# Transposes of the identity in TensorE's early waits: a retention-attention and FP4-FFN block on 8 cores

## The chip, the cores and the metric

One Trainium2 chip, all 8 NeuronCores of it (cores 0 to 3 are one die, 4 to 7 the other). Each core computes one of the eight sequences by itself; nothing is exchanged between cores. The metric is the device time of the slowest core, in microseconds. Engines are named as in the profile: PE is TensorE's matmul, PEld its weight load, DVE VectorE, ACT ScalarE, POOL GpSimd, SP SyncE, which issues the DMAs.

## What is computed

The input X has 8 sequences of 1024 tokens with 256 features, all float32. Layernorm gives xn, and the output is X plus an attention branch and a feed-forward branch, both fed by xn:

```python
xn = layernorm(X)
# attention: 8 heads of 32, no softmax; D is a decay gamma_h ** (s - t), causal
Q, K, V = rope_scaled(xn @ W_Q), rope_scaled(xn @ W_K, inverse scale), xn @ W_V
Y = ((Q @ K.T) * D) @ V
Yn = per_head_norm(Y) * gn_weight + gn_bias
attn = (silu(xn @ W_G) * Yn) @ W_O
# feed-forward: every operand is rounded to a 4-bit grid in blocks of 16
q = fp4_quant_dequant        # block scale = max|x| / 6, nearest of 0, .5, 1, 1.5, 2, 3, 4, 6
h = silu(q(xn) @ q(w_gate).T) * (q(xn) @ q(w_up).T)          # 704 wide
out = X + attn + q(h) @ q(w_down).T
```

## The kernel before

The kernel is written engine by engine: each engine has its own list of steps in an order written out by hand, and the steps wait for each other through semaphores. The 1024 tokens of a core are eight tiles of 128; `start`, `first_step`, `second_step`, `step(i)` for i from 3 to 6, and `finish` are the stages of every engine's list. Products that need more than one pass are split into a high and a low part of each operand, and three matmuls (high by high, high by low, low by high) are summed in PSUM (`product`, L1503 to L1505).

All that matters here lies in `start`, in which the weights are prepared while they arrive:

- TensorE first waits for the identity matrix from a DMA (`ident_landed`), then `wake` (L1515) transposes the identity 44 times into PSUM bank 1. Nothing reads the result.
- `centre_qkvg(0)` and `centre_qkvg(1)` (L1755) multiply the weights of q and k by a centring matrix, eight matmuls of 128x512, once those weights have landed. ScalarE copies each result out as a high part (L1323).
- `turn(0)` (L1722) transposes three blocks of weight part 0 of the gate and up weights into bank 0. It waits until that part has been rounded to the 4-bit grid: DVE finds block maxima (L763), GpSimd divides (L551), ScalarE and DVE round (L1280, L782, L789), and GpSimd scales back (L565, `rescale`).
- ScalarE copies the turned part out as its high part (L1293, `high_part`); TensorE then subtracts that from the bank by a matmul with the negated identity (`turn_rest`, L1733), and ScalarE copies the rest as the low part (L1299).
- `turn(1)` does the same for the other half, and `turn_x(0)` (L1548) turns the quantised x of tile 0, when DVE has written it (L841).
- Then come `centre_qkvg(2)` and `(3)` (L1750 and L1755, for v and g; (2) writes bank 5, (3) bank 0), the residues of the centred weights (`qkvg_rest_of`, L1764), further parts, `project_qk(0)` and so on.

In TensorE's list a step waits at its first instruction, and everything behind it waits with it. Bank 5 is not written or read by any engine before `centre_qkvg(2)`, whose first matmul starts it anew.

Of the kernel before, what the change touches and what calls it, by code (L numbers as in the profile page):

```python
# [35 lines left out]
P = 128  # L36
# [57 lines left out]
def block_kernel(nc, x, xT, w_qkg_d, w_v_d, w_o, gn_d, w_gu_d, w_down_d, waves_d, causal_d, ident_d, by_head_d,  # L94
# [3 lines left out]
    with ExitStack() as ctx:  # L98
        def sb(name, shape, dt=F32):
            return ctx.enter_context(nc.sbuf_tensor(name, shape, dt))  # L100
# [22 lines left out]
        ident = sb("ident", [P, P])  # L123
# [78 lines left out]
        bank = [banks[:, n, :] for n in range(8)]  # L202
# [212 lines left out]
        def weight_group(m):  # L415
            n, k = divmod(m, 2)
            if n < GU_PARTS:
                cols = GU_COLS[n]
                return w_gu_hi[:, k, cols], w_gu_lo[:, k, cols], lambda b: b[:, 0:cols.stop - cols.start]
            a, z = ((0, 4), (4, KF))[k]  # L420
            cols = slice((n - GU_PARTS) * P, (n - GU_PARTS + 1) * P)
            return w_dn_hi[:, a:z, cols], w_dn_lo[:, a:z, cols], lambda b: tiles(b[:, 0:(z - a) * P])
# [1077 lines left out]
        def _(pe):  # L1500
            def product(out, hi, lo, w_hi, w_lo, k, start=False, stop=False):

                pe.matmul(out, hi[:, k], w_hi[:, k], start=start, stop=False)  # L1503
                pe.matmul(out, hi[:, k], w_lo[:, k], start=False, stop=False)  # L1504
                return pe.matmul(out, lo[:, k], w_hi[:, k], start=False, stop=stop)  # L1505

            def times_both(b_sum, part, both, start=False):

                pe.matmul(b_sum, part, both[:, 0, :], start=start, stop=False)  # L1509
                return pe.matmul(b_sum, part, both[:, 1, :], start=False, stop=False)  # L1510

            def wake():

                for _ in range(WAKE):
                    pe.transpose(b_qk[:, 0:P], ident[:], ident[:])  # L1515

            def project_qk(t):

                if t == 0:
                    pe.wait_ge(qkvg_low, 2)  # L1520
                pe.wait_ge(x_low, t + 1)
                for k in range(KD):
                    ins = product(b_qk, xT_hi[:, t], xT_lo[:, t], w_qkvg_hi[:, :, 0:2 * D], w_qkvg_lo[:, :, 0:2 * D],
                                  k, start=k == 0, stop=k == KD - 1)
                ins.then_inc(qk_ready, 1)
# [14 lines left out]
            def turn_x(t):  # L1540

                pe.wait_ge(x_quant, t + 1)
                if t == 1:
                    pe.wait_ge(w_rounded[3], 2)
                if t == 2:
                    pe.wait_ge(w_low, 9)
                for k in range(KD):
                    ins = pe.transpose(b_xT[:, k * P:(k + 1) * P], xq[:, k * P:(k + 1) * P], ident[:])  # L1548
                ins.then_inc(x_turned, 1)

            def gate_up(n, t, ready):

                if n == 0:
                    pe.wait_ge(xT_low, t + 1)
                if t == 0:
                    pe.wait_ge(w_low, 2 * n + 2)
                if n == 2 and t == 0:
                    pe.wait_ge(qkvg_low_aside, 1)
                if n == 0 and t >= 1:
                    pe.wait_ge(yT_copy, t)  # L1560
                if t >= 2 and n == 1:
                    pe.wait_ge(hT_low1, t - 1)
                if t >= 2 and n == 2:
                    pe.wait_ge(hT_low0, t - 1)
                for k in range(KD):
                    ins = product(b_gu[GU_PARTS - 1 - n], xqT_hi, xqT_lo, w_gu_hi[:, :, GU_COLS[n]], w_gu_lo[:, :, GU_COLS[n]],
                                  k, start=k == 0, stop=k == KD - 1)
                ins.then_inc(ready, 1)
# [127 lines left out]
            def sources(m):  # L1696

                n, k = divmod(m, 2)
                first = PARTS[n].start
                if n < GU_PARTS:  # L1700
                    return [raw[:, t * D + k * P:t * D + (k + 1) * P] for t in range(first // D, PARTS[n].stop // D)]
                if k == 0:
                    return [raw[:, first + j * P:first + (j + 1) * P] for j in range(4)]
                return [raw[:, first + 4 * P:first + 5 * P], w_last[:, n - GU_PARTS, :]]

            def turn(m):

                n, k = divmod(m, 2)
                pe.wait_ge(w_rounded[n], 3)
                if n >= GU_PARTS and k == 1:  # L1710
                    pe.wait_ge(w_doubled, n - GU_PARTS + 1)
                before = [q for q in range(m) if HIGH_BANK[q] == HIGH_BANK[m]]
                if before:
                    pe.wait_ge(w_low, before[-1] + 1)
                if m == 3:
                    pe.wait_ge(xT_low, 1)
                if m == HIGH_ASIDE:
                    pe.wait_ge(qkvg_low, 3)
                if m == 8:
                    pe.wait_ge(kv_add, 1)  # L1720
                for j, src in enumerate(sources(m)):
                    ins = pe.matmul(bank[HIGH_BANK[m]][:, j * P:(j + 1) * P], src, ident[:], start=j == 0, stop=True,  # L1722
                                    is_transpose=True, skip_group_check=True)
                ins.then_inc(w_turned, 1)

            def turn_rest(m):

                hi, lo, shaped = weight_group(m)
                if m == HIGH_ASIDE:
                    pe.wait_ge(w_high_aside, 1)  # L1730
                else:
                    pe.wait_ge(w_high, m + 1 - (m > HIGH_ASIDE))
                pe.matmul(shaped(bank[HIGH_BANK[m]]), ident_neg[:], hi, start=False, stop=True,  # L1733
                          skip_group_check=True).then_inc(w_rest, 1)

            def centre_qkvg(m):

                c, k = divmod(m, KD)
                b = bank[CENTRE_BANK[m]]
                if c == 0:  # L1740
                    pe.wait_ge(qk_landed, 16)
                    pe.wait_ge(centre_ready, 2)
                else:
                    pe.wait_ge(g_landed, 16)
                    pe.wait_ge(by_head_landed, 16)
                    pe.wait_ge(v_centred, KD)
                    if CENTRE_BANK[m] == HIGH_BANK[0]:
                        pe.wait_ge(w_low, 1)
                    for j in range(KD):
                        pe.matmul(b[:, j * P:(j + 1) * P], w_v[:, j, k * P:(k + 1) * P], by_head[:], start=j == 0, stop=True,  # L1750
                                  skip_group_check=True)
                cols = b if c == 0 else b[:, D:]
                own = slice(0, 2 * D) if c == 0 else slice(2 * D, 3 * D)
                for r in range(KD):
                    ins = pe.matmul(cols, centre[:, int(r != k), :], w_qkg[:, r, own], start=c == 0 and r == 0, stop=True,  # L1755
                                    skip_group_check=True)
                ins.then_inc(qkvg_centred, 1)

            def qkvg_rest_of(m):

                c, k = divmod(m, KD)
                pe.wait_ge(negated, 1)
                pe.wait_ge(qkvg_high, m + 1)
                pe.matmul(bank[CENTRE_BANK[m]], ident_neg[:], w_qkvg_hi[:, k, c * 2 * D:(c + 1) * 2 * D], start=False,  # L1764
                          stop=True, skip_group_check=True).then_inc(qkvg_rest, 1)

            def start():

                wake()
                centre_qkvg(0)  # L1770
                centre_qkvg(1)
                turn(0)
                turn_rest(0)
                turn(1)
                turn_x(0)
                centre_qkvg(2)
                qkvg_rest_of(0)
                turn_rest(1)
                qkvg_rest_of(1)
                centre_qkvg(3)  # L1780
                turn(2)
                qkvg_rest_of(2)
                turn(3)
                project_qk(0)
                turn_rest(2)
                turn_rest(3)
                qkvg_rest_of(3)
                turn(4)
                turn(5)
                gate_up(0, 0, gu_c_ready)  # L1790
                turn_rest(4)
# [107 lines left out]

            pe.wait_ge(ident_landed, 16)  # L1900
            start()
            first_step()
            second_step()
# [14 lines left out]

HIGH_ASIDE = 5

WAKE = 44

HIGH_BANK = [0, 7, 7, 6, 2, 5, 0, 0, 6, 0]
CENTRE_BANK = [1, 4, 5, 0]
# [40 lines left out]
```

## Time and profile before

| | before |
|---|---|
| device time, median of 3 runs (lowest to highest) | 142.82 us (142.59 to 143.28) |
| device time of the profiled execution | 142.86 us |
| its span, first to last instruction, core 7 (slowest) | 141.1 us |
| spans of the eight cores | 137.9 to 141.1 us |
| PE, PEld busy | 92%, 78% of the span |
| DVE, ACT, POOL busy | 85%, 56%, 68% of the span |
| chain that ended last, by engine | PE 69%, DVE 12%, DMA 8%, SP's queue 5% |

Times in the rows are microseconds from the first instruction of the core. "Granted clock" is the share of TensorE's full clock of 2.4 GHz that was granted, as a mean over a stretch or over the span; 0.50 is 1.2 GHz. In a timeline, what stands in square brackets is the idle time of the engine ahead of the group, and what ended it. The end of a matmul in these rows is modelled: matmuls overlap, so a group can be shown as ending a little after the next one has begun.

### The profile page before, as it was taken

Reading aid. Unit: us, or ns where it says so; the run is one execution under the profiler, and the core shown is the slowest. Engines: PE = TensorE matmul, PEld = TensorE weight load, DVE = VectorE, ACT = ScalarE, POOL = GpSimd, SP = SyncE. Lnnn points to the kernel's source line nnn. Section 1 sums busy time; section 2 is a strip of 40 time slices with the busy share of each in tenths; the row PEclk is TensorE's granted clock in tenths of the full one; section 3 lists DMA queues with packets and bytes.
Section 4 is the critical chain, followed back from the end, with each engine's and each line's share of the span. In section 5 each row is a group of like instructions: output and inputs, shape, how many; then the busy total and the mean of one; then the engine's idle time right before and its main releaser. Section 6 shows DMA issues by size and latency. Waiting matters only on the chain.

```text
span 141.1 us, 3039 instructions; the slowest of 8 cores (137.9 to 141.1 us)
## 1 busy us (share of the span) xinstructions
PE 129.9 (92%) x1148; PEld 109.9 (78%) x1148; DVE 120.0 (85%) x258; ACT 78.6 (56%) x200; POOL 95.4 (68%) x113
## 2 busy tenths in 40 slices
PE   0996779999999999999999999999999999998792
PEld 0993268797788887888888888898888888886691
DVE  0288989499989879999898999889988988999881
ACT  4204895977786887627473845665553705265140
POOL 1459789488999896993777497569738853477500
PEclk9999977999999999999999999999999999999999
DMA  3799999995000000001000100010001001000002
GB/s 98 159 258 336 290 341 341 318 261 200 30 0 2 5 0 5 0 0 37 5 0 0 42 0 0 0 44 0 0 9 35 0 0 40 2 0 30 12 0 74
DMA packets 6030, 10.48 MB, mean 74 GB/s; under 512 B 640, under 2 KB 4352, under 8 KB 5888
## 3 DMA queue, kind: packets, MB, share of 16 engines
q1 hardware_dynamic: 5872, 10.23, 23.7%
q8 instruction: 9, 0.15, 0.4%
q10 hardware_dynamic: 144, 0.07, 0.2%
q14 instruction: 5, 0.04, 0.1%
HBM read 9.24 MB, written 1.05 MB: 73 GB/s over the span
## 4 chain that ended last, share of the span: by engine, by line
PE 69%; DVE 12%; DMA 8%; SPq 5%; ACT 2%; issue 2%; DVEq 0%
PE banks L1503 11%; PE banks L1505 11%; PE banks L1504 10%; DMA by_head<-const_by_head_dram 8%; PE banks L1509 6%; PE banks L1510 4%; PE banks L1589 4%; PE banks L1606 2%; PE banks L1574 2%; PE banks L1755 2%; PE banks L1677 2%; PE banks L1722 2%; SPq L430 1%; PE banks L1648 1%; PE banks L1643 1%
## 5 line engine op out<-in xcount | busy, mean ns | idle before, releaser
L1503 PE MATMUL banks<-w_gu_hi,xqT_hi 128*128 128x512 f32 (+1 forms) x48 | 18.8, 392 | 0.3 <-ACT yT L1253 0.3
L1505 PE MATMUL banks<-w_gu_hi,xqT_lo 128*128 128x512 f32 (+1 forms) x48 | 18.0, 375 | 0.0
L1504 PE MATMUL banks<-w_gu_lo,xqT_hi 128*128 128x512 f32 (+1 forms) x48 | 17.9, 372 | 0.0
L606 POOL TENSOR_TENSOR h_quot<-h,h_inv 128x704 f32<-128x704 f32 x7 | 9.7, 1392 | 11.8 <-DVE h_inv L881 11.6
L593 POOL TENSOR_TENSOR qk<-qk_cos,qk_sin 128x512 f32<-128x512 f32 x8 | 11.1, 1392 | 4.5 <-DVE qk_cos L853 4.5
L1503 PE MATMUL banks<-w_qkvg_hi,xT_hi 128*128 128x512 f32 x32 | 13.5, 420 | 0.0
L618 POOL TENSOR_TENSOR rstd<-var_eps,power 128x9 f32<-128x9 f32 x7 | 12.8, 1827 | 0.5
L1505 PE MATMUL banks<-w_qkvg_hi,xT_lo 128*128 128x512 f32 x32 | 12.6, 394 | 0.0
L1504 PE MATMUL banks<-w_qkvg_lo,xT_hi 128*128 128x512 f32 x32 | 12.5, 391 | 0.0
L1509 PE MATMUL banks<-w_dn_both,hT_hi 128*128 128x256 f32 x42 | 11.5, 297 | 0.0
L1515 PE MATMUL banks<-ident 128*128 128x128 f32 x44 | 7.6, 356 | 3.8 <-DMA ident<-const_ident_dram 3.8
L551 POOL TENSOR_TENSOR raw<-raw,w_inv 128x1024 f32<-128x1024 f32 (+2 forms) x5 | 8.1, 1629 | 4.0 <-DVE w_inv L776 3.9
L1510 PE MATMUL banks<-w_dn_both,hT_hi 128*128 128x256 f32 x42 | 10.8, 281 | 0.0
L600 POOL TENSOR_TENSOR gate_gn<-gate,gn 128x512 f32<-128x512 f32 x8 | 10.4, 1294 | 0.1
L1503 PEld LDWEIGHTS banks<-w_gu_hi,xqT_hi 128*128 128x128 f32 x48 | 9.0, 188 | 1.7 <-issue 0.7
L1515 PEld LDWEIGHTS banks<-ident 128*128 128x128 f32 x44 | 7.3, 191 | 3.8 <-DMA ident<-const_ident_dram 3.8
L1505 PEld LDWEIGHTS banks<-w_gu_hi,xqT_lo 128*128 128x128 f32 x48 | 9.0, 188 | 1.3
L1504 PEld LDWEIGHTS banks<-w_gu_lo,xqT_hi 128*128 128x128 f32 x48 | 9.1, 189 | 1.0
L848 DVE SCALAR_TENSOR_TENSOR qk_sin<-banks,rstd,waves 128x512 f32<-128x512 f32 x8 | 6.0, 748 | 3.9 <-PE banks L1505 3.9
L565 POOL TENSOR_TENSOR raw<-raw,w_scale 128x1024 f32<-128x1024 f32 (+2 forms) x5 | 8.1, 1628 | 0.4
L1509 PEld LDWEIGHTS banks<-w_dn_both,hT_hi 128*128 128x128 f32 x42 | 7.9, 188 | 0.5
L1510 PEld LDWEIGHTS banks<-w_dn_both,hT_hi 128*128 128x128 f32 x42 | 7.9, 188 | 0.3
(172 smaller groups left out, 413.0 us busy)
## 6 DMA issues: line engine op xcount, KB each, us to landing
waves<-const_waves_dram SPq DMA_DIRECT2D x1, 2304.0 KB, 15.8
x_in<-in_x_dram SPq DMA_DIRECT2D x8, 128.0 KB, 10.4
raw<-in_w_gu_dram SPq DMA_DIRECT2D x2, 512.0 KB, 9.2
xT_in<-in_xT_dram SPq DMA_DIRECT2D x8, 128.0 KB, 9.7
out_dram<-y_out SPq DMA_DIRECT2D x8, 128.0 KB, 1.8
waves<-const_waves_dram SPq DMA_DIRECT2D x2, 384.0 KB, 11.9
raw<-in_w_down_dram SPq DMA_DIRECT2D x2, 352.0 KB, 10.9
w_qkg<-in_w_qkg_dram SPq DMA_DIRECT2D x1, 512.0 KB, 9.5
```

What stands on the lines that cost most here:

```text
L551: pool.tensor_tensor(blocks(raw[:, cols]), blocks(raw[:, cols]), spread(w_inv[:, at]), ALU.mult).then_inc(w_divided, 1)
L565: pool.tensor_tensor(blocks(raw[:, cols]), blocks(raw[:, cols]), spread(w_scale[:, at]), ALU.mult).then_inc(w_rounded[n], 1)
L593: pool.tensor_tensor(qk[:], qk_cos[:], qk_sin[:], ALU.add).then_inc(rope_add, 1)
L600: pool.tensor_tensor(gate_gn[:, t % 2, :, :], gate[:].unsqueeze(1).broadcast_to([P, 2, D]), gn[:], ALU.mult).then_inc(gate_scaled, 1)
L606: pool.tensor_tensor(blocks(h_quot[:]), blocks(h[:]), spread(h_inv[:]), ALU.mult).then_inc(h_divided, 1)
L618: pool.tensor_tensor(rstd[:, (t + 3) % RING, 0:1 + H], var_eps[:], power[:], ALU.pow).then_inc(rstd_ready, 1)
L1503: pe.matmul(out, hi[:, k], w_hi[:, k], start=start, stop=False)
L1504: pe.matmul(out, hi[:, k], w_lo[:, k], start=False, stop=False)
L1505: return pe.matmul(out, lo[:, k], w_hi[:, k], start=False, stop=stop)
L1509: pe.matmul(b_sum, part, both[:, 0, :], start=start, stop=False)
L1510: return pe.matmul(b_sum, part, both[:, 1, :], start=False, stop=False)
L1515: pe.transpose(b_qk[:, 0:P], ident[:], ident[:])
```

## The change

The number of transposes in `wake` goes from 44 to 50. A new helper `keep_awake(n)` issues n more transposes of the identity, into bank 5 instead of bank 1; it is called with 7 behind the centring of q and k (ahead of `turn(0)`), with 4 between `turn(0)` and `turn_rest(0)`, and with 2 between `turn(1)` and `turn_x(0)`. No other engine's list changes, and no wait is added.

```diff
+            def keep_awake(n):
+
+                for _ in range(n):
+                    pe.transpose(bank[SPARE_BANK][:, 0:P], ident[:], ident[:])
...
                 wake()
                 centre_qkvg(0)
                 centre_qkvg(1)
+                keep_awake(7)
                 turn(0)
+                keep_awake(4)
                 turn_rest(0)
                 turn(1)
+                keep_awake(2)
                 turn_x(0)
...
-WAKE = 44
+WAKE = 50
+SPARE_BANK = 5
```

## Rows read from the trace of the kernel before

**Rows 1.** The page's first line, span in us:

```profile
span 141.1 us, 3039 instructions; the slowest of 8 cores (137.9 to 141.1 us)
```

**Rows 2.** Span and mean granted TensorE clock of each core:

```profile
core 0: 137.9 us, clock 1.000
core 1: 139.3 us, clock 1.000
core 2: 138.1 us, clock 1.000
core 3: 139.0 us, clock 1.000
core 4: 140.1 us, clock 0.988
core 5: 137.9 us, clock 1.000
core 6: 139.4 us, clock 0.988
core 7: 141.1 us, clock 0.988
```

**Rows 3.** Timeline of PE, core 7: start, duration, instructions, [idle before]:

```profile
12.60 3.70 PE L1755 MATMUL banks<-w_qkg,centre 128*128 128x512 f32 x8 [1.22 <-DMA w_qkg<-in_w_qkg_dram]
17.00 0.55 PE L1722 MATMUL banks<-ident,raw 128*128 128x128 f32 x3 [0.70 <-POOL raw L565]
18.13 0.44 PE L1733 MATMUL banks<-w_gu_hi,ident_neg 128*128 128x384 f32 x1 [0.58 <-ACT w_gu_hi L1293]
...
19.23 0.64 PE L1548 MATMUL banks<-ident,xq 128*128 128x128 f32 x2 [0.32 <-DMA by_head<-const_by_head_dram]
```

**Rows 4.** PE timelines: cores 1, 3, 4 (two rows each), then 5, 6:

```profile
12.82 3.70 PE L1755 MATMUL banks<-w_qkg,centre 128*128 128x512 f32 x8 [1.92 <-DMA w_qkg<-in_w_qkg_dram]
16.87 0.55 PE L1722 MATMUL banks<-ident,raw 128*128 128x128 f32 x3 [0.35 <-POOL raw L565]
...
11.94 3.70 PE L1755 MATMUL banks<-w_qkg,centre 128*128 128x512 f32 x8 [1.13 <-DMA w_qkg<-in_w_qkg_dram]
16.57 0.55 PE L1722 MATMUL banks<-ident,raw 128*128 128x128 f32 x3 [0.93 <-POOL raw L565]
...
11.51 3.70 PE L1755 MATMUL banks<-w_qkg,centre 128*128 128x512 f32 x8 [0.84 <-DMA w_qkg<-in_w_qkg_dram]
16.68 0.55 PE L1722 MATMUL banks<-ident,raw 128*128 128x128 f32 x3 [1.47 <-POOL raw L565]
...
15.47 0.55 PE L1722 MATMUL banks<-ident,raw 128*128 128x128 f32 x3 [0.54 <-POOL raw L565]
...
15.92 0.55 PE L1722 MATMUL banks<-ident,raw 128*128 128x128 f32 x3 [1.23 <-POOL raw L565]
```

**Rows 5.** Windows, core 7, PE: stretch, busy (instructions), granted clock, DMA share, GB/s:

```profile
18.00:19.00 1.00, 0.77 (x4) 1.00 0.92 318
19.00:20.00 1.00, 0.77 (x3) 0.66 1.01 339
...
21.00:22.00 1.00, 1.00 (x3) 0.50 1.09 366
```

**Rows 6.** Chain that ended last, core 7: start, duration, what:

```profile
20.96 1.71 PE banks L1755 x4
...
23.83 0.87 PE banks L1755 x4
24.70 0.44 PE banks L1722 x4
```

**Rows 7.** Windows, core 7, L1515 alone: stretch, PE, PEld (instructions), clock, DMA, GB/s:

```profile
5.00:6.00 1.00, 1.00 (x7) 1.00 (x6) 1.00 0.62 150
...
10.00:11.00 1.00, 1.00 (x12) 1.00 (x11) 1.00 0.90 274
```

## The prediction

> **What bounds the kernel now.** I read the cores first, then the chain of waits of the slowest core, then TensorE's own timeline up to 30 us, core by core. The time is that of the slowest core, core 7. Its span is 141.1 us [rows 1], and the profiled execution took 142.86 us, so 1.76 us lie outside the span; the shown runs' median, 142.82, is practically the same, and I take the sum against 142.86.
>
> The cores do the same work on the same amount of data, and still their spans differ by 3.2 us [rows 2]. Two things make that difference. The reader is to look for them in the start of `turn(0)`, the first three transposes of weight part 0 (L1722): 17.00 us on core 7 [rows 3], and between 15.47 and 16.87 on five others [rows 4]. Subtract it from each core's span:
> - cores at full clock: core 1 139.3 - 16.87 = 122.43, core 3 139.0 - 16.57 = 122.43, core 5 137.9 - 15.47 = 122.43 [rows 2, 4];
> - cores whose mean granted clock is 0.988: core 4 140.1 - 16.68 = 123.42, core 6 139.4 - 15.92 = 123.48, core 7 141.1 - 17.00 = 124.10 [rows 2 to 4].
>
> So, first, when weight part 0 is ready decides when a core may begin (`turn(0)` waits for GpSimd's rescaling, L565, which nothing on TensorE feeds). Second, from there every core needs 122.45 us, plus 1.0, 1.0 and 1.65 us on the three cores whose clock fell. That is a fixed surcharge for the fall, and it isn't made up again up to the end, because TensorE is the bound of most of what follows.
>
> On core 7 the windows show where it happens: the granted clock is 1.00 in 18 to 19 us, 0.66 in 19 to 20, and 0.50 in 21 to 22 [rows 5], that is, the lower of its two levels, 1.2 in place of 2.4 GHz, from about 19.3 on. The chain shows that TensorE's work is then the path: the same step, four centring matmuls of 128x256 (L1755), takes 1.71 us from 20.96 and 0.87 from 23.83 [rows 6]. What did the engine do before the fall? It waited 0.70 us ahead of `turn(0)`, 0.58 ahead of the residue of part 0 and 0.32 ahead of `turn_x(0)`, with three transposes or one matmul between two waits [rows 3]. These are the very places that the change fills. Cores 1, 3 and 5 have such waits too [rows 4] and kept their clock, so the length of the waits alone doesn't decide it; I can't say from the trace which core is hit in the next execution, only that three of eight were here.
>
> **The change, part by part.** It removes and moves nothing, adds no wait and no DMA, and passes no other queue; it adds 19 transposes of the identity to TensorE's queue, into a bank that nobody reads before `centre_qkvg(2)` overwrites it. One transpose costs 0.44 / 4 = 0.11 us at the upper clock [rows 6], and double that, 0.22, at the lower one, since the step above doubled.
>
> Its benefit: if the clock stays up, core 7 loses its 1.65 us and ends at 17.00 + 122.45 = 139.45; core 4 ends at 16.68 + 122.45 = 139.13, and core 6 at 138.37. Next in line is core 1, at 139.3 [rows 2].
>
> Its costs, from what sits behind the new instructions on the in-order engine:
> - *Six more at first*: 6 x 0.11 = 0.66 us. Behind them `centre_qkvg(0)` waits for the q and k weights anyway: 1.22 us on core 7 [rows 3], 1.92, 1.13 and 0.84 on cores 1, 3 and 4 [rows 4]. Hidden on the four late cores. On the early cores (0, 2, 5, 6) even the full 0.66 leaves an end under 139.1, so it can't set the time.
> - *Seven behind the centring*: 0.77 us. They stand ahead of `turn(0)`, for which ScalarE's high part (L1293) waits, and with it the whole kernel. The idle time there is 0.70 on core 7 [rows 3], 0.35, 0.93 and 1.47 on cores 1, 3 and 4 [rows 4]. To it I add some 0.2 us, as a matmul's shown end contains a tail in which the next one already streams: three transposes are shown with 0.55 us [rows 3], and three steps are 0.33. So core 7 has 0.90 for 0.77, cost 0; cores 3 and 4 too. Core 1 has 0.55, cost 0.22: it ends at 139.3 + 0.22 = 139.52. If DVE absorbs that, it is 0; without any tail it is 0.42. I take 0.22; the tail has a row, the absorption has none. On the early cores the rest is small: 1.23 of waiting on core 6, 0.54 on core 5 [rows 4], and cores 0 and 2, with spans of 137.9 and 138.1 [rows 2], have 1.4 us to spare.
> - *Four behind `turn(0)`*: 0.44 us against 0.58 + 0.2 of waiting for ScalarE's copy [rows 3]. Hidden. *Two behind `turn(1)`*: 0.22 against 0.32 [rows 3]. Hidden. If they weren't, they would cost at most 0.66 together.
>
> Sum: the slowest core is then core 1 with 139.5, core 7 right behind it with 139.45, and 139.5 + 1.76 = **141.3 us**, 1.1% under 142.86. The terms are few and each is small against the 1.65 that goes.
>
> Does a transpose of the identity keep the clock up? The trace of before has something near: the 44 at first. On core 7 seven of them touch the microsecond from 5 to 6 and twelve the one from 10 to 11 [rows 7]; weight loads go from 6 to 11, close to twice the rate, while the engine did nothing else at all. (The column for the clock reads 1.00 in both, so before the first fall it is no witness; the rate is.) Transposes alone brought the clock up here. That they also hold it, no row shows, but it is the same engine activity.
> The Trainium skill, "TensorE: Matmul & The Clock Gate", Part 4 on transposes, says the opposite, that in transpose mode the upper clock "doesn't engage" and that it doesn't count as busy in the same way. By that rule the falls stay and the time is that of the first rival below. The trace disagrees where it can be asked, with 7 against 12 transposes in a microsecond.
>
> **The rivals.**
> 1. *The padding doesn't hold the clock.* The falls stay where they were, the transposes lie in waits, and nothing moves on core 7: 142.9 us. For it: what raises the clock needn't be what holds it. Against it: the rate in rows 7. Beside it stands the weaker form, that the falls get rarer but one of the late cores still has one, because the 1.47 us on core 4 are filled by half only [rows 4]: core 4 would end at 140.1 as before, giving 141.9, and core 1 with a fall of 1.0 at 140.5, giving 142.3.
> 2. *The padding becomes the path.* Slower than before. The place is ahead of `turn(0)` on a late core, and it decides when the clock is already low there: seven transposes then take 7 x 0.22 = 1.54 against 0.90 of cover on core 7, so +0.64, and the next four 0.88 against 0.78, +0.10. With the falls unchanged that is 142.86 + 0.74 = 143.6. Against it: on core 7 the clock was still 1.00 from 18 to 19 us [rows 5], when all the places for it are past but the last, and cores 4 and 6 have the longest waits there [rows 4].
> 3. *The fall was cover for another wait*, so that DVE takes over once TensorE is faster. Then part of the 1.65 would come back. Against it: three cores without a fall show 122.43 each, with no such remainder [rows 2, 4], so what is late next is already in the 122.45.
>
> **How the numbers follow.** The forecast (141.3; the cost on core 1 puts its end between 139.3 and 139.7, and the shown runs scatter by -0.2 and +0.5 about their median, so 140.9 to 141.9) gets 0.70. A remaining fall on a late core (141.9 to 142.4) gets 0.12, no effect at all (142.5 to 143.3) 0.11, the padding on the path (over 143.5) 0.05, and another slowdown that I don't see 0.02. The third rival is inside the second figure. A measurement of this kernel can tell about 0.5% from no change, so faster means under 142.1 and slower over 143.5. The forecast and half of the remaining falls are faster, 0.76; the other half, no effect and a little of the rest are the same, 0.18; slower 0.06. The range reaches to the remaining fall: 140.9 to 142.4.
>
> **What would show each step.** Right, if no core shows a granted clock under 1.00 between 14 and 25 us, if span minus the start of `turn(0)` is about 122.4 on all eight cores, and if the rows for `turn(0)` name GpSimd with a remainder of 0.1 to 0.8 us of idle time (on core 1's like none). Wrong, if clocks of 0.99 remain on some cores and their difference stays at 123.4 or more (rival 1), if `turn(0)` starts right behind the seventh transpose and over 1 us later than GpSimd's end (rival 2), or if the difference is above 122.45 at full clock (rival 3, or a cost that I have missed).

## The result, and the profile after

The changed kernel took 141.39 us (median; 141.22 to 142.01) against 142.99 us of the kernel before in the same series: a ratio of 0.989, 95% interval 0.9847 to 0.9932. That is faster by more than the 0.5% that can be told here. Ratios and counts below leave out executions in which one die as a whole ran slower, or which took over 1.5% longer than the fastest of their kernel; single ones are named where they bear on the argument. The profiled execution took 141.43 us, with a span of 139.6 us on core 3, so 1.83 us lie outside the span.

All cores of the kernel after, span and mean granted clock, to be read against [rows 2]:

```profile
core 0: 138.7 us, clock 1.000
core 1: 138.2 us, clock 1.000
core 2: 138.1 us, clock 1.000
core 3: 139.6 us, clock 1.000
core 4: 138.9 us, clock 1.000
core 5: 138.4 us, clock 1.000
core 6: 138.0 us, clock 1.000
core 7: 139.1 us, clock 1.000
```

No core is at 0.988 any more, and what is left of the spread, 1.6 us, is the time at which weight part 0 is ready (GpSimd's L565 ends between 15.49 and 17.17 us on the eight cores). TensorE's timeline of core 3 shows the new transposes (L1520) in their places; lines behind `wake` are five higher than before, so `turn(0)` is L1727, the centring L1760 and `turn_x(0)` L1553 (compare [rows 3]):

```profile
15.27 0.93 PE L1520 MATMUL banks<-ident 128*128 128x128 f32 x7
17.22 0.55 PE L1727 MATMUL banks<-ident,raw 128*128 128x128 f32 x3 [1.02 <-POOL raw L565]
17.61 0.60 PE L1520 MATMUL banks<-ident 128*128 128x128 f32 x4
18.35 0.45 PE L1738 MATMUL banks<-w_gu_hi,ident_neg 128*128 128x384 f32 x1
18.64 0.49 PE L1727 MATMUL banks<-ident,raw 128*128 128x128 f32 x3
18.96 0.38 PE L1520 MATMUL banks<-ident 128*128 128x128 f32 x2
19.44 0.44 PE L1553 MATMUL banks<-ident,xq 128*128 128x128 f32 x2
```

`turn(0)` still waits for GpSimd, 1.02 us even behind the seven: nothing was pushed back on this core. Span minus the start of `turn(0)` is 139.6 - 17.22 = 122.38, the 122.4 of a core without a fall. The windows and the chain of core 3 answer to [rows 5] and [rows 6] (stretch, PE busy, granted clock, DMA, GB/s; then start, duration, what):

```profile
18.00:19.00 1.00, 0.86 (x7) 1.00 1.09 372
19.00:20.00 1.00, 0.90 (x9) 1.00 0.98 343
20.00:21.00 1.00, 1.00 (x8) 1.00 0.98 304
21.00:22.00 1.00, 1.00 (x7) 1.00 1.11 345
```

```profile
20.33 0.86 PE banks L1760 x4
...
22.28 0.87 PE banks L1760 x4
```

The step that took 1.71 and 0.87 us before takes 0.86 and 0.87. The gain is where it was looked for.

### The profile page after: what moved, and what is told of

Read it like the earlier page. It is cut to its first block, busy times and chain, and to the rows that moved or that the text cites. A ratio compares the mean times of both kernels' runs of the same rounds, so it can differ in the third digit from the quotient of the medians.

```text
span 139.6 us, 3077 instructions; the slowest of 8 cores (138.0 to 139.6 us)
## 1 busy us (share of the span) xinstructions
PE 129.4 (93%) x1167; PEld 109.7 (79%) x1167; DVE 119.7 (86%) x258; ACT 78.6 (56%) x200; POOL 94.7 (68%) x113
## 4 chain that ended last, share of the span: by engine, by line
PE 70%; DVE 16%; DMA 4%; ACT 3%; POOL 3%; issue 2%; SPq 1%; DVEq 0%
PE banks L1503 11%; PE banks L1505 11%; PE banks L1504 11%; PE banks L1509 6%; PE banks L1510 4%; PE banks L1594 4%; DMA x_in<-in_x_dram 4%; PE banks L1611 2%; PE banks L1727 2%; DVE raw L782 2%; PE banks L1579 2%; PE banks L1682 2%; PE banks L1653 1%; PE banks L1648 1%; PE banks L1675 1%
## 5 line engine op out<-in xcount | busy, mean ns | idle before, releaser
L1515 PE MATMUL banks<-ident 128*128 128x128 f32 x50 | 7.1, 314 | 3.8 <-DMA ident<-const_ident_dram 3.8
L1515 PEld LDWEIGHTS banks<-ident 128*128 128x128 f32 x50 | 6.9, 166 | 3.8 <-DMA ident<-const_ident_dram 3.8
L565 POOL TENSOR_TENSOR raw<-raw,w_scale 128x1024 f32<-128x1024 f32 (+2 forms) x5 | 8.2, 1632 | 1.1 <-DVE raw L789 0.8
L891 DVE SCALAR_TENSOR_TENSOR h_quot<-banks,h_quot 128x704 f32<-128x704 f32 x7 | 6.2, 891 | 2.1 <-ACT banks L1243 2.1
```

Of the source, the lines that this page charges most:

```text
L565: pool.tensor_tensor(blocks(raw[:, cols]), blocks(raw[:, cols]), spread(w_scale[:, at]), ALU.mult).then_inc(w_rounded[n], 1)
```

## The experiments

The question was whether the absence of the falls is the cause, and which of the four parts brings it. A profile is one execution, so the kernels were also run more often, and of each execution the mean granted clock of every core was kept. A core under 0.994 is called low here. "Slowest low" counts executions whose slowest core was low; it need not be slowest because of the fall. Ratios are to the kernel before in the same series (three series, on chips that differ: the kernel before had medians of 142.51, 143.14 and 142.61 us in them). Rows 1, 2, 3 and 5 of the table are of the first series, rows 4, 6 and 10 of the third, the others of the second, and the change was also measured in one of its own.

| transposes: first / behind centring / two later | low cores | slowest low | ratio, 95% interval |
|---|---|---|---|
| 44 / 0 / 0, 0 (before) | 39 of 88 | 11 of 11 | 1.0022 (0.9985 to 1.0059) |
| 50 / 0 / 0, 0 | 40 of 80 | 10 of 10 | 1.0025 (0.9994 to 1.0056) |
| 44 / 7 / 0, 0 | 16 of 96 | 10 of 12 | 0.997 (0.9935 to 1.0005) |
| 44 / 0 / 4, 0 | 18 of 88 | 7 of 11 | 0.9976 (0.9939 to 1.0014) |
| 44 / 0 / 4, 2 | 5 of 96 | 4 of 12 | 0.9915 (0.9885 to 0.9946) |
| 50 / 0 / 4, 2 | 5 of 88 | 4 of 11 | 0.9924 (0.9888 to 0.9959) |
| 44 / 7 / 4, 2 | 5 of 80 | 3 of 10 | 0.9908 (0.9879 to 0.9938) |
| 50 / 7 / 4, 2 (the change; both series) | 0 of 96 | 0 of 12 | 0.989; again 0.9907 (0.9866 to 0.9948) |
| 50 / 14 / 8, 4 | 1 of 88 | 1 of 11 | 0.993 (0.9897 to 0.9963) |
| 30 / 7 / 4, 2 | 37 of 88 | 11 of 11 | 0.9976 (0.9938 to 1.0014) |

**The kernel before, again.** No edit.

> The kernel before, unchanged, to see the clock of every core in several executions. Theory A: a fall (mean clock of about 0.988) on about 3 of 8 cores in each execution, on changing cores; executions in which the latest core is spared are near 141.5 us and the others 142.5 to 143.3. Rival (the three low cores of the one profile were an accident): falls on fewer than 1 core in 8, and the same times all the same.

39 of 88 cores were low, 2 to 6 in each execution, and in all eleven the slowest core was one of them. Three of eight in the one profile was no accident. The expected executions with a spared latest core didn't occur among these; the fastest took 142.24 us. The kernel before also ran beside the other kernels in the three series: 278 of 552 cores were low there, and in 68 of 69 executions the slowest core was one of them. The one execution left had no low core at all, and with 141.01 us it was the fastest of them, with no instruction added (its series has a median of 142.61). But one of the low cores of this profile had a fall at another place than the prediction named. Core 4, timeline and windows (columns as above; L1755 and L1722 are the lines of the kernel before):

```profile
11.99 5.40 PE L1755 MATMUL banks<-w_qkg,centre 128*128 128x512 f32 x8 [2.00 <-DMA w_qkg<-in_w_qkg_dram]
17.22 0.49 PE L1722 MATMUL banks<-ident,raw 128*128 128x128 f32 x3
```

```profile
13.00:14.00 1.00, 1.00 (x3) 0.72 0.95 227
14.00:15.00 1.00, 1.00 (x2) 0.50 1.03 230
15.00:16.00 1.00, 1.00 (x3) 0.50 0.96 291
16.00:17.00 1.00, 1.00 (x3) 0.58 1.10 366
```

Here the clock fell in the middle of the centring, after a wait of 2.00 us for its weights: eight matmuls took 5.40 us instead of 3.70, and `turn(0)` then started without any wait for GpSimd. On cores 2, 3 and 6 of the same execution it fell between 17 and 19 us, behind `turn(0)` as on core 7 in [rows 5]. From the end of GpSimd's L565 to the end of the span these three took 123.66 to 124.02 us and core 4 took 123.48, against 122.45 to 122.80 on the four cores that kept their clock.

**One part at a time.** First the six more at first:

```diff
-                keep_awake(7)
-                keep_awake(4)
-                keep_awake(2)
```

> Only the six more at first (50 in place of 44). Theory A: they end well before the waits around weight part 0, so falls stay at about 3 cores of 8 and the time at 142.6 to 143.3 us. Rival B: this part alone gives the gain, 141.2 to 141.8 us.

40 of 80 low, no gain: theory A. All six low cores of its profile fell between 17 and 20 us, behind the centring, where the six more at first don't reach; core 4 (timeline, then windows):

```profile
16.63 0.45 PE L1738 MATMUL banks<-w_gu_hi,ident_neg 128*128 128x384 f32 x1 [0.58 <-ACT w_gu_hi L1293]
```

```profile
17.00:18.00 1.00, 0.68 (x6) 0.84 1.04 363
18.00:19.00 1.00, 1.00 (x6) 0.50 1.04 335
```

Then only the seven:

```diff
-WAKE = 50
+WAKE = 44
...
-                keep_awake(4)
-                keep_awake(2)
```

> Only the seven transposes behind the centring of q and k; 44 at first, none around weight part 0. Theory A (what goes is the fall of TensorE's clock around 17 to 22 us, and activity in the waits there prevents it): the largest wait is filled, so cores below a mean clock of 0.995 get rare, at most 1 core in 16, and the time is 141.3 to 141.8 us. Rival B (the six more at first do it, or the clock has no part in it): as many low cores as before the change, about 3 of 8, and 142.6 to 143.3 us.

Neither. The share of low cores fell from 39 of 88 to 16 of 96, and the time by 0.3%, with an interval that reaches from no change to 0.65%. Both numbers belong together: the time is that of the slowest of eight, and one core in six was enough to put a low core at the end of 10 of 12 executions. Then only the four and two:

```diff
-WAKE = 50
+WAKE = 44
...
-                keep_awake(7)
```

> Only the four and two transposes around weight part 0; 44 at first, none behind the centring. Theory A: the wait ahead of the first transposes of weight part 0 (0.35 to 1.47 us) stays open, the two later ones are filled, so falls get rarer, about 1 core of 8, and the time lies between, 141.4 to 142.6 us. Rival B: no change, 142.6 to 143.3 us.

The time is within the range for theory A, the share of low cores below the one in eight that it named, and it is most of the gain of the whole change, from six transposes, fewer than the seven. Then the four alone:

```diff
-WAKE = 50
+WAKE = 44
...
-                keep_awake(7)
...
-                keep_awake(2)
```

> Only the four behind the first transposes of weight part 0; 44 at first. Seven alone left 16 low cores of 96, four and two together 5 of 96, none of them about 40 of 88. If four carry it: 5 to 9 of 96 and a ratio to before of 0.991 to 0.994. If the four are no better than the seven, though they fill less: 16 or more of 96 and a ratio near 0.997.

18 of 88, so the four are no better than the seven. With the two added the share was 5 of 96; the two alone weren't tried. Five of this kernel's cores were low in its profile; on cores 2 and 7 the fall came during the centring again, ahead of all the places that the four could fill, and on cores 0, 4 and 5 at 18 to 19 us, behind the four.

**The first part, and the wait ahead of the centring.** The change without its first part:

```diff
-WAKE = 50
+WAKE = 44
```

> The change without its first part: 44 at first, and seven, four and two as in the change. Theory A (the parts in the waits around weight part 0 prevent the falls; the six at first do nothing for them): no more than 1 core in 24 with a mean clock below 0.994, and 141.2 to 141.6 us, as the whole change. Rival (the six close the first wait, ahead of the q and k weights, through which some falls come): 2 to 4 cores of 96 low again and a median above 141.7 us.

The rival was nearer: 5 of 80 low against 0 of 96 with the six. (Two executions that aren't in the table's count, 144.92 and 145.85 us, had three low cores more.) By time the two can't be told apart, 0.9908 and 0.9907. One of the five is in its profile, core 2, and it lies ahead of the places looked at so far, during the centring (timeline with GpSimd's row, then windows):

```profile
3.36 6.72 PE L1515 MATMUL banks<-ident 128*128 128x128 f32 x44 [3.36 <-DMA ident<-const_ident_dram]
12.91 5.40 PE L1760 MATMUL banks<-w_qkg,centre 128*128 128x512 f32 x8 [2.84 <-DMA w_qkg<-in_w_qkg_dram]
...
16.84 1.50 POOL L565 TENSOR_TENSOR raw<-raw,w_scale 128x768 f32<-128x768 f32 x1 [0.15 <-DVE raw L789]
...
18.14 0.93 PE L1520 MATMUL banks<-ident 128*128 128x128 f32 x7
18.91 0.49 PE L1727 MATMUL banks<-ident,raw 128*128 128x128 f32 x3
```

```profile
12.00:13.00 1.00, 0.09 (x1) 1.00 0.91 319
13.00:14.00 1.00, 1.00 (x2) 0.85 1.11 319
14.00:15.00 1.00, 1.00 (x3) 0.50 0.91 238
...
16.00:17.00 1.00, 1.00 (x2) 0.50 1.06 355
18.00:19.00 1.00, 1.00 (x9) 1.00 1.04 357
```

The 44 ended at 10.08, the weights came 2.84 us later, and the clock was down from between 13 and 14 us to 17. It cost this core nothing that shows: from GpSimd's end at 18.34 to the end of the span (140.9) it took 122.56 us, as a core without a fall. It ended last because its weight part 0 came last, and the longer centring lay in the wait for it. To test this place by itself, the padding at first was shortened with the rest of the change left in:

```diff
-WAKE = 50
+WAKE = 30
```

> The change with 30 in place of 50 transposes at first; seven, four and two as in the change. The first padding ends some 2 us earlier, so the wait ahead of the q and k weights grows by that. Theory D (there are two places for a fall: the wait ahead of the q and k weights, covered by the transposes at first, and the waits around weight part 0, covered by the 13): falls come back, but ahead of or during the centring, between 11 and 17 us, on 1 core in 4 or more, and the time is 142.2 to 143.2 us. Rival (the transposes at first matter only for raising the clock once): at most 1 core in 20 low and 141.3 to 142.1 us.

37 of 88 low, and nearly the whole gain gone: theory D. In the profile all three low cores have it where it was expected, as core 4 (timeline with GpSimd's row, then windows):

```profile
11.63 5.39 PE L1760 MATMUL banks<-w_qkg,centre 128*128 128x512 f32 x8 [2.42 <-DMA w_qkg<-in_w_qkg_dram]
...
15.02 1.50 POOL L565 TENSOR_TENSOR raw<-raw,w_scale 128x768 f32<-128x768 f32 x1
...
17.62 0.49 PE L1727 MATMUL banks<-ident,raw 128*128 128x128 f32 x3
```

```profile
11.00:12.00 1.00, 0.37 (x1) 0.82 0.93 311
12.00:13.00 1.00, 1.00 (x2) 0.50 1.01 260
...
15.00:16.00 1.00, 1.00 (x4) 0.97 0.95 296
```

Here the fall costs time: core 4's `turn(0)` came 1.10 us after GpSimd's end, and from that end to the end of the span the three took 123.28 to 123.51 us, against 122.59 on core 2. So there are two places for a fall, each with its own padding. Core 2 of the same execution waited 2.69 us at this place and kept its clock, so a long wait makes a fall possible, not certain. And the seven:

```diff
-                keep_awake(7)
```

> The change without the seven: 50 at first, four and two around weight part 0. Four and two alone left 5 low cores of 96. Theory D: if those five came through the wait ahead of the q and k weights, the six more take most of them: 0 to 2 of 96, and the time is that of the change to 0.1%. Rival (they came through the wait that the seven fill): 4 or more of 96 again, and the time 0.1 to 0.3% above the change.

5 of 88, with 50 at first. The rival by its count, though these are few, and four and two with 44 at first had as many. None was in the profile taken, so which place these five had isn't shown, and the ratios can't separate 0.9924 from the change.

**What the padding costs.** Twice as much in the waits:

```diff
-                keep_awake(7)
+                keep_awake(14)
...
-                keep_awake(4)
+                keep_awake(8)
...
-                keep_awake(2)
+                keep_awake(4)
```

> Twice the padding in the waits: 14, 8 and 4. By the change's trace this is more than the waits hold: the seven further ones are 0.77 us against 0 to 1.0 us of rest ahead of the transposes of weight part 0. Theory A with TensorE's order as the path: these start up to 0.77 us later and the slowest core ends 0.4 to 0.9 us later, 141.8 to 142.4 us, with no falls. Rival C (the path into this stage is VectorE's chain to the quantised x, and weight part 0 has slack): the end moves by less than 0.2 us, 141.2 to 141.6.

The median was 141.9 us, the change's in the same series 142.07 (ratios 0.993 and 0.9907, their intervals overlap): no cost that can be told, and yet only in part for rival C's reason. (Theory A's 141.8 to 142.4 us decides nothing, as the change itself lies in it in this series.) First core 0 of this kernel, GpSimd and TensorE, then core 7:

```profile
15.32 1.50 POOL L565 TENSOR_TENSOR raw<-raw,w_scale 128x768 f32<-128x768 f32 x1
...
16.21 1.69 PE L1520 MATMUL banks<-ident 128*128 128x128 f32 x14
17.74 0.49 PE L1727 MATMUL banks<-ident,raw 128*128 128x128 f32 x3
...
15.75 1.50 POOL L565 TENSOR_TENSOR raw<-raw,w_scale 128x768 f32<-128x768 f32 x1 [0.15 <-DVE raw L789]
...
15.44 1.69 PE L1520 MATMUL banks<-ident 128*128 128x128 f32 x14
17.30 0.55 PE L1727 MATMUL banks<-ident,raw 128*128 128x128 f32 x3 [0.17 <-POOL raw L565]
```

On core 0 weight part 0 was ready at 15.32 + 1.50 = 16.82 and `turn(0)` started at 17.74, 0.92 late. From GpSimd's end to the end of the span (139.9) it took 123.08 us, where the eight cores of the change's profile take 122.42 to 122.57: so some 0.55 of the 0.92 came through. Core 4 was 0.70 late and took 123.22. A shorter delay cost nothing, as rival C has it: core 1 was 0.32 late and took 122.50. On core 7 the part was ready only at 17.25 and `turn(0)` started 0.05 later; it took 122.55. So the longer padding delays cores whose weights are early, and here it delayed them too much: core 7, whose part was ready last, ended at 139.8, and behind it ended cores 0 (139.9), 4 (140.2) and 5 (140.5), whose parts had been ready earlier. Core 5 set the time. It was delayed by 1.03 us, but then waited 0.70 for the weights of g, so what the doubling cost this execution as a whole isn't shown.

**Ordinary matmuls in place of transposes.**

```diff
-                    pe.transpose(bank[SPARE_BANK][:, 0:P], ident[:], ident[:])
+                    pe.matmul(bank[SPARE_BANK][:, 0:P], ident[:], ident[:], start=True, stop=True)
```

> The change with its 13 transposes in the waits issued as ordinary matmuls of the identity by the identity, same shapes and bank. Theory A (a transpose counts for the clock as a matmul does): same as the change, at most 1 core in 24 low, 141.2 to 141.6 us. Rival (a transpose counts less than a matmul): the change itself would keep some falls which this kernel doesn't, and this one is faster by 0.2 us or more.

0 of 48 low, ratio 0.9917 (0.9877 to 0.9957), against the change's 0.9907 in the same series. It isn't the equal exchange that was meant: its profile has 26 matmuls for the 13 calls, so each was issued as two, and the padding was twice as long (line, count, shortest, median and longest in ns, first and last start in us).

```profile
L1520 PE MATMUL banks<-ident x26: 273/275/275, 15.9 to 19.5; 128*128 128x128 f32 x26
```

Whether a transpose counts a little less than a matmul stays open; that transposes are nearly enough is shown by the change.

**The change, again.** No edit.

> The change as it is, to see the clock of every core in more executions. Theory A: no core in 50 below a mean clock of 0.994, 141.2 to 141.6 us. Rival (it only makes falls rarer): 3 or more low cores of 96, and executions above 142 us where the latest core is one of them.

0 of 64, with the 32 of the first series 0 of 96. A ninth execution that isn't in this count, 144.34 us, did have one: core 5, with 0.988, ended at 142.6 us and the next core at 139.9. With it the share is 1 of 104, so the change makes falls rare and doesn't end them. Of the times the expected 141.2 to 141.6 us missed: the median was 142.07, with the kernel before at 143.14 in this series, and single executions without a low core reached 142.8. The ratio, 0.9907, agrees. In the profile of this series the spans follow the start of `turn(0)` (15.97 to 17.40 us) less closely: the difference lies between 122.10 and 122.81. That the other executions differ by the arrival of the weights is inferred, not shown.

## Why the prediction was right, and where it wasn't

The forecast was 141.3 us, from 140.9 to 142.4; 141.39 was measured. That they agree to 0.1 us is partly luck: the 0.22 us forecast as a cost wasn't paid, and the latest `turn(0)` happened to come 0.22 us later than before (17.22 against 17.00). In the second series the same kernel had a median of 142.07. The gain, about 1%, was found in both.

- *The surcharge of a fall, and that it goes*: right. All eight cores of the profile after end 122.37 to 122.52 us behind the start of `turn(0)`, without the 1.0 to 1.65 on top. That the falls are the cause, and not another effect of the 19 instructions, is shown from two sides. The two kernels with other counts of transposes but about as many low cores as before (40 of 80, 37 of 88) gain 0.2% at most by their ratios, with intervals that hold no change, and those whose executions seldom end on a low core gain 0.7 to 1.1%. And the one execution of the kernel before without a low core took 141.01 us, where the median of its series was 142.61.
- *The padding holds the clock up*: right; the first rival fell. By the Trainium skill ("TensorE: Matmul & The Clock Gate", Part 4) in transpose mode the upper clock "doesn't engage", and the mode doesn't count as busy in the same way. The runs disagree: without the 13 in the waits, and 50 at first, 40 of 80 cores were low; with them 0 of 96, or 1 of 104 with the execution of 144.34 us.
- *Three of eight were hit, and which is hit next can't be told*: right that it changes; the share is nearer four of eight, 39 of 88 and 278 of 552.
- *"Six more at first ... hidden"*: right as a cost (on cores 5 and 7 of the profile after the centring started right behind them, but `turn(0)` no more than 0.12 us behind GpSimd's end), but the step gave them no benefit, and looked for falls between 17 and 22 us only. There is a second place, ahead of the centring, which no core of the first profile of the kernel before shows, and one core of the second does. With 30 at first it takes nearly the whole gain back; with 44 some falls are left, and no loss of time that can be told.
- *"Seven behind the centring ... cost 0.22" on the latest core*: mis-sized. The step carried a late `turn(0)` to the end one for one. In the repeated profile of the change the seven delayed core 7; GpSimd's row, `turn(0)`, VectorE's quantised x and `turn_x(0)`:

```profile
15.46 1.49 POOL L565 TENSOR_TENSOR raw<-raw,w_scale 128x768 f32<-128x768 f32 x1
...
17.40 0.49 PE L1727 MATMUL banks<-ident,raw 128*128 128x128 f32 x3
...
18.76 0.42 DVE L841 TENSOR_TENSOR xq<-banks,x_scale 128x256 f32<-128x256 f32 x1
...
19.30 0.38 PE L1553 MATMUL banks<-ident,xq 128*128 128x128 f32 x2
```

  `turn(0)` came at 17.40, 0.45 behind GpSimd's end at 16.95, where 0.05 is usual. `turn_x(0)` came 1.90 us after it, where 2.22 lie between them on core 3 of the profile after: it needs the quantised x from VectorE, which didn't move: that begins 1.81 us behind GpSimd's end here and 1.80 on core 3. From GpSimd's end to the end of the span (139.5) it took 122.55, inside the usual 122.42 to 122.57. So 0.40 of delay cost less than 0.1, and only longer ones, as in the doubled kernel, come through. The step had named this ("if DVE absorbs that, it is 0") and set it aside for want of a row.
- *Four and two*: hidden, right: from `turn(0)` to `turn_x(0)` it is 2.22 us on core 3 after and 2.23 on core 7 before [rows 3]. But the step spoke of their cost alone; of the parts tried, they are the strongest.
- *"The slowest core is then core 1"*: core 3 was slowest, since the weights arrive in another order in each execution. The reasoning, the core with the latest `turn(0)` (17.22 here), held. The sign given for it, 0.1 to 0.8 us of idle time left ahead of `turn(0)`, missed: core 3 had 1.02.
- *Rivals 2 and 3*: neither showed in the change. The padding can become the path, as cores 0 and 4 of the doubled kernel show, but the median with twice the padding didn't rise measurably. No new wait ate the gain.

## What to carry to other kernels

When the cores of one program differ in span, subtract a common event from each span before looking at any engine: what remains sorts the cores into late starters and slowed ones. The event must be one that the suspected engine can't delay: with 30 at first, core 4's span minus the start of `turn(0)` is 122.18 and hides its fall, while its span minus GpSimd's end is 123.28 and shows it. Where the time is the slowest of eight cores, a remedy that spares most of them buys little until it spares nearly all (16 low cores of 96 left 0.3% of gain, 5 of 96 gave 0.85%), so a part that looks useless alone can still be needed. Idle waits of an engine whose clock depends on its activity can be filled with throwaway work, as long as it fits them: thirteen transposes did here, and twice as many made early cores end behind the latest one.

## What was not expected of the hardware

A fall needs no long wait right ahead of it: on core 6 of the repeated profile of the kernel before the clock went to 0.50 at about 17 us, after waits of 1.09 and 0.58 us with matmuls on either side of each. A wait of 2.69 us on another core (30 at first) left it up.

A shorter dip, with mean clocks of 0.997 to 0.999, appears in most kernels with padding, in the change on 16 of 96 cores, and on 9 of the 552 of the kernel before. In the profile with only four and two it lies at the end of the span, when TensorE has no instruction left (core 1; its last matmuls start at 136.57):

```profile
138.00:140.00 2.00, 0.00 (x0) 0.71 0.19 66
```

All six other cores with such a mean clock in the profiles taken have it there too, behind their last matmul, so it costs them nothing. The two profiles of the change have no such core, so where the dip lies in the change isn't shown.
